# First cross-attention layer: the scores of a batch in one block, and a new step order on every engine

## The diff under test

In the first layer, TensorE computes the scores of all four quarters in one call. The order is first matmul of quarters 0 to 3, then second matmul of quarters 0 to 3; before it was quarters 0 and 1, then, after two transpositions, quarters 2 and 3. The one block waits for everything that either of the two waited for. The transposition of quarter 1 of the batch before opens TensorE's step. ScalarE takes the quarters' exponentials in the order 0, 1, 2, 3 instead of 0, 2, 1, 3, with the copies at other places. GpSimd normalises quarters 3 and 2 of the batch before, then 1 and 0 of this one. VectorE's list is reordered. The second layer's lists stay as they were.

```diff
--- before.py
+++ after.py
@@ -168,18 +168,18 @@
                     ins = nc.tensor.matmul(psV, cT[u][:, c, :], xw[:, 2, c, :], start=(c == 0), stop=(c == KC - 1))
                 ins.then_inc(v_done, 1)
 
-            def scores(b, u, q0):
+            def scores(b, u, q0, count=2):
                 if q0 == 0:
                     pe.wait_ge(q_ready, b + 1)
                     pe.wait_ge(k_ready, b + 1)
                     pe.wait_ge(v_ready, b + 1)
-                else:
+                if q0 + count == NQ:
                     if later(b, 2):
                         pe.wait_ge(x_added, b - 1)
                     if later(b, 1):
                         pe.wait_ge(exp_done[3], b)
                 for c in range(KC):
-                    for q in (q0, q0 + 1):
+                    for q in range(q0, q0 + count):
                         ins = nc.tensor.matmul(psS[:, q, c * 2 * T:(c + 1) * 2 * T], qT[u][32 * q:32 * q + 32, c, :],
                                                kT[u][32 * q:32 * q + 32, c, :, :], start=True, stop=True,
                                                tile_position=(32 * q, 0))
@@ -216,13 +216,12 @@
                 ins.then_inc(o_done, 1)
 
             def step(i, par):
-                do(scores, i, par, 0, 0)
+                do(turn, i, par, -1, 1)
                 do(turn_tokens, i, par, 1)
+                do(scores, i, par, 0, 0, NQ)
                 do(turn, i, par, -1, 0)
-                do(scores, i, par, 0, 2)
-                do(turn, i, par, -1, 1)
+                do(turn, i, par, -1, 3)
                 do(queries, i, par, 1)
-                do(turn, i, par, -1, 3)
                 do(turn, i, par, -1, 2)
                 do(keys, i, par, 1)
                 do(heads, i, par, -1)
@@ -278,13 +277,13 @@
 
             def step(i, par):
                 do(copy_xT, i, par, 1)
+                do(copy_pT, i, par, -1, 1)
                 do(exponentials, i, par, 0, 0)
-                do(copy_pT, i, par, -1, 1)
-                do(exponentials, i, par, 0, 2)
                 do(copy_pT, i, par, -1, 3)
                 do(exponentials, i, par, 0, 1)
+                do(exponentials, i, par, 0, 2)
+                do(copy_oT, i, par, -1)
                 do(copy_q, i, par, 1)
-                do(copy_oT, i, par, -1)
                 do(exponentials, i, par, 0, 3)
 
             def step_masked(i, par):
@@ -337,8 +336,10 @@
                     do(normalise, i, par, 0, 0)
                     do(normalise, i, par, 0, 1)
                 else:
-                    for q in (0, 2, 1, 3):
-                        do(normalise, i, par, 0, q)
+                    do(normalise, i, par, -1, 3)
+                    do(normalise, i, par, -1, 2)
+                    do(normalise, i, par, 0, 1)
+                    do(normalise, i, par, 0, 0)
                 do(deviation, i, par, -3)
                 do(add_bias, i, par, 2)
 
@@ -418,20 +419,20 @@
                 nc.vector.tensor_scalar(row(mv, b), row(sums, b), 1.0 / D, None, ALU.mult).then_inc(mv_done, 1)
 
             def step(i, par):
+                do(reciprocal, i, par, -1, 3)
                 do(maximum, i, par, 0, 0)
                 do(maximum, i, par, 0, 1)
-                do(mean_of, i, par, -2)
-                do(reciprocal, i, par, -1, 3)
+                do(copy_pT, i, par, -1, 0)
                 do(maximum, i, par, 0, 2)
                 do(maximum, i, par, 0, 3)
-                do(copy_pT, i, par, -1, 0)
+                do(copy_pT, i, par, -1, 2)
                 do(reciprocal, i, par, 0, 0)
-                do(copy_pT, i, par, -1, 2)
+                do(reciprocal, i, par, 0, 1)
+                do(mean_of, i, par, -2)
+                do(normalise, i, par, 2)
+                do(copy_k, i, par, 1)
                 do(reciprocal, i, par, 0, 2)
-                do(copy_k, i, par, 1)
-                do(normalise, i, par, 2)
                 do(square_of, i, par, -2)
-                do(reciprocal, i, par, 0, 1)
                 do(copy_v, i, par, 1)
                 do(variance_of, i, par, -2)
                 do(add_output, i, par, -1)
```

## What the kernel has to compute

```python
# x: (32, 128, 256), ctx: (32, 128, 256), float32
Q = proj(layernorm(x), w_q, b_q)      # 16 heads of 16
K = proj(ctx, w_k, b_k)
V = proj(ctx, w_v, b_v)
scores = einsum('bhqd,bhkd->bhqk', Q, K) / 4
attn = softmax(scores, axis=-1)
out = einsum('bhqk,bhkd->bhqd', attn, V)
x = x + einsum('bsd,ed->bse', merge_heads(out), w_o) + b_o
# then: expert attention, a masked cross-attention of the same shape, an expert FFN
```

## Baseline

| what | us |
|---|---|
| time, median of 3 runs (lowest to highest) | 3256.96 (3255.68 to 3257.72) |
| time of the profiled execution | 3262.55 |
| span of the profiled execution | 3260.8 |
| 192 us of the first layer (128 to 320): TensorE matmul busy | 188.83 |
| the same: TensorE weight loads | 149.10 |
| the same: ScalarE | 157.81 |
| the same: VectorE | 137.54 |
| the same: GpSimd | 110.15 |

### One profiled run, no edit

The page is one execution under the profiler, slowest core; times in us unless marked ns, Lnnn a source line. Parts: engine busy times, 40 slices in busy tenths (PEclk is TensorE's granted clock), DMA queues, the critical chain, the costliest instruction groups (busy, mean ns, idle before and its releaser), DMA issues. The chain is left out here.

```text
span 3260.8 us, 68483 instructions
## 1 busy us (share of the span) xinstructions
PE 2991.4 (92%) x18532; PEld 2512.3 (77%) x18532; DVE 2406.0 (74%) x6449; ACT 1391.5 (43%) x5060; POOL 1544.6 (47%) x1912
## 2 busy tenths in 40 slices
PE   5999689999999999999999999996999758988995
PEld 4777578888888888888888888874777638988995
DVE  5777367777777777777777777776999577888853
ACT  4888433333333333333333333334888403333341
POOL 3555334444444444444444444443555206777785
PEclk9999679999999999999999999997999679999998
DMA  2000222222222222222212222211000313333333
GB/s 86 13 14 13 100 86 71 71 72 71 72 72 71 71 71 71 72 71 71 71 71 72 71 71 71 71 68 42 13 14 13 100 36 72 66 70 72 77 55 78
DMA packets 111649, 205.51 MB, mean 63 GB/s; under 512 B 10370, under 2 KB 41347, under 8 KB 110851
## 3 DMA queue, kind: packets, MB, share of 16 engines
q1 hardware_dynamic: 91266, 175.97, 15.9%
q0 software_dynamic: 15360, 20.98, 4.1%
q10 hardware_dynamic: 4864, 6.82, 0.7%
HBM read 138.72 MB, written 31.46 MB: 52 GB/s over the span
## 5 line engine op out<-in xcount | busy, mean ns | idle before, releaser
L984 DVE SCALAR_TENSOR_TENSOR X<-ea_psE,ea_gn,X 128x256 f32<-128x256 f32 x1536 | 613.7, 476 | 65.7 <-PE ea_psE L1060 45.9
L899 POOL TENSOR_TENSOR raw<-raw 128x128 f32<-128x128 f32 x256 | 145.6, 569 | 668.6 <-DVE raw L965 668.6
L965 DVE SCALAR_TENSOR_TENSOR raw<-ea_psE,ea_G,raw 128x128 f32<-128x128 f32 x1536 | 440.8, 343 | 28.9 <-PE ea_psE L1032 25.0
L1032 PE MATMUL ea_psE<-W,xs 128*128 128x512 f32 x1536 | 409.2, 406 | 0.0
L1032 PE MATMUL ea_psE<-ea_W,xs 128*128 128x512 f32 x1536 | 407.7, 405 | 0.0
L314 POOL TENSOR_TENSOR x_pr<-x_pr,x_rr 128x512 f32<-128x512 f32 x256 | 271.4, 1060 | 273.9 <-DVE x_rr L392 273.7
L1060 PE MATMUL ea_psE<-W,ea_cs 128*128 128x512 f32 x1536 | 379.8, 400 | 0.0
L1060 PE MATMUL ea_psE<-ea_W,ea_cs 128*128 128x512 f32 x1536 | 379.8, 400 | 0.0
L267 ACT ACTIVATE x_pr<-x_psS,x_nm 128x128 f32<-128x128 f32 x1024 | 368.3, 405 | 20.3 <-DVE x_nm L388 20.2
L885 ACT ACTIVATE raw<-ea_psE,ea_gn 128x256 f32<-128x256 f32 x512 | 201.0, 475 | 332.3 <-PE ea_psE L1060 332.3
L1060 PEld LDWEIGHTS ea_psE<-W,ea_cs 128*128 128x128 f32 x1536 | 281.0, 188 | 64.2
(11 more groups left out here) (186 smaller groups left out, 5515.1 us busy)
## 6 DMA issues: line engine op xcount, KB each, us to landing
xs<-xs_dram SPq DMA_DIRECT2D x66, 1024.0 KB, 5.6
ea_stage<-in_hw SPq DMA_DIRECT2D x64, 288.0 KB, 5.4
ea_W<-ea_split SPq DMA_DIRECT2D x64, 288.0 KB, 2.6
W<-ea_split SPq DMA_DIRECT2D x64, 288.0 KB, 2.6
ff_stage<-in_fw SPq DMA_DIRECT2D x32, 512.0 KB, 3.9
x_cT<-in_ctxT SPq DMA_DIRECT2D x64, 128.0 KB, 2.0
xs_dram<-ei_xs SPq DMA_DIRECT2D x32, 256.0 KB, 2.0
X<-in_x SPq DMA_DIRECT2D x4, 1024.0 KB, 12.0
```

Source lines behind the costliest of these rows:

```text
L965: ins = nc.vector.scalar_tensor_tensor(out=acc, in0=src, scalar=w, in1=acc, op0=ALU.mult, op1=ALU.add)
L984: nc.vector.scalar_tensor_tensor(out=xb, in0=src, scalar=gn[:, b, 2 * j + e:2 * j + e + 1], in1=xb, op0=ALU.mult, op1=ALU.add).then_inc(ad ...
L1032: ins = nc.tensor.matmul(out, xs[u][:, b, px, c, :], W[s][pw][:, col:col + 512], start=(k == 0), stop=(k == len(PARTS) * KC - 1))
```

## A guess before measuring

The prediction took a ring of scores, maximum and exponentials to bound the first layer: 2.0 + 7.1 + 0.05, about 9.15 us a batch. Gaining 0.46 us over 32 batches, 15 us, gave 3242 us, range 3229 to 3257.

## On the chip

The kernel now needs 0.76% less time.

The kernel after took 3232.59 us (median of 4 runs, 3229.46 to 3233.49) against 3257.09 us before (median of 4): 24.5 us less, a ratio of 0.9924 with a 95% interval of 0.9906 to 0.9941. The profiled execution took 3232.32 us, with a span of 3230.5 us.

A forecast was written before the change was run, and what follows sets the result against it.

The forecast's parts named there:

- 1.4 us for the block of eight matmuls: TensorE, first cross-attention layer: estimated length of the merged score block with weight loads, giving TensorE's order 8.9 us a batch.
- 1.06 as the best case: TensorE's merged score block: 1.06 us if the four row groups overlapped perfectly.
- A new ring: First layer: scores, maximum, four quarters of exponentials, next scores; about 9.15 us a batch, setting the pace rather than TensorE.
- The first two terms: Scores to first exponential, taken as 2.0 us, and ScalarE's stretch of exponentials, 7.80 - 0.7 = 7.1 us.
- the third: The signal from the last exponential to the next scores, taken as 0.05 us.
- ScalarE's 1.6 us of idle time: ScalarE before, after a batch's last exponential: idle 1.6 us until the next batch's scores are ready.
- The addition in time: Output's addition ends about 1.65 us after the output product began; it only just fits ahead of the next scores.
- the copy taken out of the exponentials: ScalarE's exponentials' stretch loses one copy of turned probabilities, 0.60 us with 0.23 of idle, about 0.7 net.
- 0.46 us a batch over 32 batches, 15 us: First layer's whole forecast gain; the second layer and both expert stages keep their order.
- The way to the other side: Late VectorE copies add 0.6 us to the ring: 9.75 us, kernel about 3261 us; chance of slower 0.13.

## Review

### Why the kernel became faster, and the prediction right in direction and range but too small in size

**Main cause.** The time fell by 24.5 us; the first cross-attention layer became 23.9 us shorter, and a batch in it went from 9.66 to 9.03 us. It takes both parts of the change: the scores of all four quarters (a quarter is four of the 16 heads) in one block, and the new order of every engine's list of operations. With the new order but the scores in two blocks as before, a batch took 9.27 us, the layer was 18.1 us shorter, and the kernel took 3239.84 us against 3252.14 for the kernel before beside it. With the scores merged but every other list as before, a batch took 10.10 us and the kernel 3264.68 us against 3253.28: slower. The order takes a hidden wait (a pause of 0.28 us in the weight loads) off TensorE's list, and in every profiled run that had it the clock stayed up in the second batch. The one block takes the time of one of the two old blocks off that list, which only the new order can use.

**What the scores in one block cost.** The prediction took 1.4 us for the block of eight matmuls, a guess that no row bore out, with 1.06 as the best case. It measured 1.08 us from start to next start, nearly the same as an old block of four. Against the run with the new order and two blocks, whose list took 9.27 us with no wait in the matmul rows, the list of the kernel after takes 9.07 - 0.38 - 0.30 = 8.39 us without its waits, 0.88 less. A pause of 0.18 us is still hidden in it, ahead of quarter 2's transposition, behind the VectorE copy that ends at 129.82 (from its timeline of weight loads):

```profile
129.93 0.42 PEld L194 LDWEIGHTS x_psT<-consts,x_pr 128*128 128x128 f32 x4 [0.18 <-issue]
```

Only 0.24 of the 0.88 us became time.

**A new ring sets the pace.** A ring is a closed chain of waits that leads from one batch's scores to the next batch's scores. The prediction had one: the scores, a maximum, four quarters of exponentials, and the next scores, 9.15 us with its three terms 2.0 + 7.1 + 0.05. This was the right mechanism. It measured 1.86 (scores to first exponential) + 6.98 (to the end of the last) + 0.23 (to the next scores) = 9.07 us in the batch read, 9.03 on average. The first two terms were taken 0.26 us too long and the third 0.18 us too short, so the sum came out close partly by luck. Two tests bear the ring out. One more exponential a batch (0.34 us) made a batch 9.32 us, and the kernel 3244.54 us. Matmuls of 0.45 us more on TensorE, ahead of its wait for VectorE's copy, left a batch at 9.03 us. Before, TensorE was at its limit with 98% busy; after, it is 92% busy (175.96 of 192 us), and what it lacks it waits for.

The prediction also read ScalarE's 1.6 us of idle time before as a wait for the next batch's scores. The row shows another releaser, the transposition of the tokens (L143), which stood behind the first score block in TensorE's list before:

```profile
137.86 0.38 ACT L252 ACTIVATE x_xT<-x_psB 128x256 f32<-128x256 f32 x1 [1.57 <-PE x_psB L143]
```

**The addition in time.** The prediction said that the output's addition to x would only just fit ahead of the next scores. It ended 0.27 us before them (135.60 to 135.87), level with the last exponential (135.64). So the line of work on VectorE that ends in the addition is as long as the exponentials' ring, within 0.04 us. Whether the addition is what makes every second batch 9.07 instead of 8.98 us was not tested. With the merge in the old lists the addition did not fit, and the scores waited 0.88 us for it.

**The step that missed: the gain was sized by the steady ring of one batch alone, and the order of the lists was held to be worth only the copy taken out of the exponentials.** The forecast was 0.46 us a batch over 32 batches, 15 us. Three stretches gave more. First, from the third to the 31st batch's scores the gain was 0.62 us a batch, 17.4 us where the forecast makes 12.9. The ring was 0.12 us shorter than taken, and the pace before was 9.66 on average, since every second batch is longer than the one that was read (9.61). Second, the first two batches gave 4.8 us where the forecast makes 0.9. Before, TensorE's granted clock fell to 0.50 of full speed (1.2 GHz) for about 10 us in the second batch, which then took 13.93 us; after, it stayed at 1.00. Third, from the 31st batch's scores on, the gain was 1.8 us for 0.9. The forecast also took TensorE before as bound by its list of work. It was not quite: the same two blocks of scores in another order run in 9.27 us, 0.34 less than the batch read before. Of this 0.23 us is in the transpositions, where the loads of the fourth no longer stand right behind VectorE's copy (131.51 to 131.63 before), and 0.10 in the output product, which no longer stands right ahead of the scores. All in all the order without the merge was worth 18.1 of the layer's 23.9 us.

**The clock goes with the order.** In the profiled executions it fell around the second batch with the lists as before (the kernel before, and the two runs with merged scores in the old lists, one of them with one move of the new order) and stayed at 1.00 with the new ones (the kernel after and four variants of it, the one with two score blocks among them). From 42 to 44 us TensorE was busy for 0.42 to 0.81 us in the first three and for 1.55 to 1.72 us in the other five.

**The way to the other side.** The prediction named late copies on VectorE as the risk, 0.6 us on the ring. That did not come in the change as made, though VectorE's line has nothing to spare. It came in the runs that merged the scores with fewer of the moves: there VectorE's late addition or late reciprocal closed rings of 10.10 and 9.97 us.

What stays open: what exactly let the clock hold in the second batch (no run changed the idle times there alone), what adds 0.09 us to every second batch (each engine's loop holds two batches, and the kernel before alternates too, 9.61 and 9.72 us), and whether some but not all of the other moves would do.

### What to carry to other kernels

A merge of work on a full engine joins all of its waits too, so look for the rings that it closes, across batches and through every in-order list, before counting the slot saved; here the merge alone lost 11 us, and with the lists reordered around it the layer gained 24, of which the order without the merge gave 18. A matmul row that looks unbroken can hide a wait that only the weight loads show (0.28 us here). Count the filling of a pipeline apart from its steady pace: here its first two batches gave 4.8 us, most of it clock.

### What the runs showed of the hardware

The order within the block did not matter. Four quarters interleaved and pair after pair took 1.15 and 1.16 us for 16 matmul records; in either, slices of 0.1 us in the middle of the block held 8 to 11 of them, mostly 8, where a block of two quarters held mostly 4. That block of 8 records took 1.13 us. What lets the second pair start beside the first is not shown by these runs.

Between matmuls on 32 rows and on 128 the weight loads pause. In the kernel before it was 0.33 us behind each score block and 0.17 us ahead of the second (from its timeline of weight loads):

```profile
127.66 0.20 PEld L143 LDWEIGHTS x_psB<-consts,x_xn 128*128 128x128 f32 x2 [0.33 <-issue]
127.83 0.47 PEld L194 LDWEIGHTS x_psT<-consts,x_pr 128*128 128x128 f32 x4
128.46 0.73 PEld L183 LDWEIGHTS x_psS<-x_kT,x_qT 32*128 32x128 f32 x8 [0.17 <-issue]
129.53 0.42 PEld L194 LDWEIGHTS x_psT<-consts,x_pr 128*128 128x128 f32 x4 [0.33 <-issue]
```

The Trainium skill, in the page "TensorEngine Tiling (Array Packing)", section Key Properties, says that changing the tiling mode drains TensorE. These pauses agree with it. The matmul rows show less of them: in the run with the new order and two blocks, a quarter's transposition took 0.44 us to the next start between other matmuls, 0.49 behind a score block (131.04 to 131.53) and 0.59 between two of them (129.39 to 129.98). One block for two takes two such changes out of each batch.
